# Moving two of three embedding-tower steps in a recommendation kernel: 3, 9, 14 to 4, 9, 13

## The edit

Pair 0's tower stands in step 4 instead of step 3, and pair 2's in step 13 instead of step 14. Pair 1's stays in step 9. The steps that close and park the banks move along. The table of what each round needs and the order of SyncE's loads stay as they are.

```diff
-    TOWER_STEPS = (3, 9, 14)
+    TOWER_STEPS = (4, 9, 13)
```

## What the kernel has to compute

```python
dense_out = jnp.maximum(dense_features @ dw1 + db1, 0.0) @ dw2 + db2
idx = jnp.argmax(sparse_features[:, :, None] == tokenizers[None, None, :], axis=2)
gathered = emb_tables[jnp.arange(7)[None, :], idx]
h = jnp.maximum(jnp.einsum('bfe,feh->bfh', gathered, sw1) + sb1, 0.0)
sparse_out = jnp.einsum('bfh,fho->bfo', h, sw2) + sb2
concat = jnp.concatenate([dense_out, sparse_out.reshape(B, -1)], axis=1)   # B x 256
flattened = jnp.einsum('bi,bj->bij', concat, concat).reshape(B, -1)        # B x 65536
logits = jnp.maximum(flattened @ pw1 + pb1, 0.0) @ pw2 + pb2
return jax.nn.sigmoid(logits).squeeze()
```

## Baseline

| | us |
|---|---|
| time, median of 3 runs | 1441.53 |
| the three runs | 1432.41, 1441.53, 1441.60 |
| time of the profiled execution | 1433.17 |
| its span | 1431.5 |
| TensorE matmul busy | 1425.1 (100%) |
| VectorE busy | 1199.8 (84%) |
| ScalarE busy | 392.3 (27%) |
| GpSimd busy | 78.8 (6%) |

### Profiler output for the unedited kernel

How to read it: one execution, slowest core, us unless ns; L and a number is a source line. 1 busy time by engine, 2 the same in 40 slices (tenths; PEclk the granted TensorE clock), 3 DMA queues, 4 the chain that set the end, 5 groups by cost and what they waited for, 6 DMA issues and landing times.

```text
span 1431.5 us, 15255 instructions
## 1 busy us (share of the span) xinstructions
PE 1425.1 (100%) x6315; PEld 1171.9 (82%) x6315; DVE 1199.8 (84%) x1078; ACT 392.3 (27%) x301; POOL 78.8 (6%) x67
## 2 busy tenths in 40 slices
PE   9999999999999999999999999999999999999999
PEld 6787878888888888888888888888888888888887
DVE  7986988888888888888888888888888888888885
ACT  4423233222222322222232222223223222222321
POOL 6870000000000000000000000000000000000000
PEclk9999999999999999999999999999999999999999
DMA  7572743342242333333234223342322422234420
GB/s 198 144 204 66 226 138 117 105 129 88 93 142 88 118 106 114 103 114 106 88 115 147 89 88 102 107 144 89 115 90 88 135 100 88 92 108 123 147 88 1
DMA packets 69930, 162.49 MB, mean 114 GB/s; under 512 B 12298, under 2 KB 12298, under 8 KB 69902
## 3 DMA queue, kind: packets, MB, share of 16 engines
q1 hardware_dynamic: 67116, 158.74, 34.8%
q0 software_dynamic: 1888, 1.84, 0.7%
q10 hardware_dynamic: 898, 1.60, 0.4%
HBM read 161.10 MB, written 1.05 MB: 113 GB/s over the span
## 4 chain that ended last, share of the span: by engine, by line
PE 99%; DMA 0%; POOL 0%; ACT 0%; DVE 0%; issue 0%; POOLq 0%; DVEq 0%; ACTq 0%
PE psum L924 98%; DMA bias_lane<-in_L_rec_db 0%; PE psum L1047 0%; PE psum L1055 0%; PE psum L1039 0%; PE psum L957 0%; PE psum L1017 0%; PE psum L1005 0%; DVE prod L641 0%; POOL bias_lane L455 0%; DVE tower_in_t L873 0%; ACT x_head L547 0%; ACT w_head L558 0%; POOL bias_lane L457 0%; PE psum L997 0%
## 5 line engine op out<-in xcount | busy, mean ns | idle before, releaser
L924 PE MATMUL psum<-w_head,x_head 128*128 128x512 f32 x2056 | 494.0, 390 | 1.4 <-ACT w_head L558 1.4
L924 PE MATMUL psum<-w_tail,x_head 128*128 128x512 f32 x2056 | 495.1, 390 | 0.0
L924 PE MATMUL psum<-w_head,x_tail 128*128 128x512 f32 x2056 | 493.5, 389 | 0.0
L924 PEld LDWEIGHTS psum<-w_head,x_tail 128*128 128x128 f32 x2056 | 385.7, 188 | 83.0 <-issue 3.3
L924 PEld LDWEIGHTS psum<-w_tail,x_head 128*128 128x128 f32 x2056 | 386.2, 188 | 81.9 <-issue 2.4
L924 PEld LDWEIGHTS psum<-w_head,x_head 128*128 128x128 f32 x2056 | 386.5, 188 | 81.4 <-ACT w_head L558 1.6
L524 ACT CAST w_head<-w_ij 128x1024 fp32r<-128x1024 f32 x128 | 134.6, 1052 | 953.3 <-PE psum L924 953.2
L716 DVE STREAM_SHUFFLE prod<-rows 128x1024 f32<-128x1024 f32 x252 | 327.0, 1354 | 0.0
L697 DVE TENSOR_TENSOR w_tail<-w_ij,w_head 128x1024 fp32r<-128x1024 f32 x128 | 156.3, 1221 | 196.1 <-ACT w_head L524 196.1
L703 DVE TENSOR_TENSOR x_tail<-prod,x_head 128x2048 fp32r<-128x2048 f32 x128 | 293.5, 2293 | 3.9 <-ACT x_head L529 3.9
L728 DVE TENSOR_TENSOR prod<-prod,rows 128x2048 f32<-128x2048 f32 x125 | 288.7, 2309 | 0.0
(11 more groups left out here) (89 smaller groups left out, 84.7 us busy)
## 6 DMA issues: line engine op xcount, KB each, us to landing
w_ij<-in_L_rec_pw SPq DMA_DIRECT2D x257, 256.0 KB, 3.0
w_ji<-in_L_rec_pw SPq DMA_DIRECT2D x119, 512.0 KB, 4.8
rows<-features_dram SPq DMA_DIRECT2D x39, 512.0 KB
w_ji<-in_L_rec_pw SPq DMA_DIRECT2D x15, 256.0 KB, 5.3
rows<-features_dram SPq DMA_DIRECT2D x28, 128.0 KB
tower_in<-in_L_rec_emb_tables,row POOLq DMA_INDIRECT x48, 4.6
features_dram<-feat ACTq DMA_DIRECT2D x3, 256.0 KB, 2.9
w_ji<-in_L_rec_pw ACTq DMA_DIRECT2D x2, 256.0 KB, 6.5
```

The source lines that it names most:

```text
L924: return pe.matmul(psum[:, bank, :], x[:, parity, u, bank * P:(bank + 1) * P], w[:, parity, u, :], start=start, stop=stop)
```

## On the chip

Run time went up by 0.54%.

Over 12 runs each, the kernel with the change took 1442.80 us (1441.28 to 1443.94) and the kernel before 1432.59 us (1432.20 to 1441.60). The ratio is 1.0054, with a 95% interval of 1.0035 to 1.0072: it is slower, by between a third and three quarters of a per cent. The two medians alone lie 10.2 us apart, a ratio of 1.0071. Three of the twelve runs of before took 1441.4 to 1441.6 us and the other nine 1432.2 to 1432.8, and two of those three were among the first three, so that the median printed with the kernel, 1441.53 us, lies 9 us above that of all twelve; what the three lost no trace shows, and it stays open. The profiled execution of before took 1433.17 us.

What follows compares the result with a forecast made beforehand. The prediction took TensorE to bound the kernel and added a 7.6 us wait ahead of step 6 to 1441.5 us, giving 1449.1 us. It predicted 1449 us, range 1439 to 1457.

Steps and rivals of the forecast that it cites:

- the start of the sum: Whole kernel before the change: its time taken as 1441.5 us, to which the predicted loss was added.
- the wait, 7.6 us: Ahead of step 6: TensorE idles about 7.6 us, as the heads come at 96.04 us and are due at 88.42.
- the fall of the clock: Step 6, if the granted clock falls in the idle time: half a step at half speed adds 5.4 us.
- no position of the towers can take time away: Whole kernel: TensorE holds 99% of the chain that ended last, and product matmuls waited only 1.4 us in all.
- the first pair's chain: Store, row loads, spreading, multiplying and heads before step 6: 3.26 us of slack, all moved later by 10.88 us.
- The rival, row loads that land in 4 us: Row loads before step 6: about 4 us instead of 11.7, heads ready by 88.4 us, time stays 1441.5 us.
- nothing gives the wait back: Steps after step 6: VectorE is faster per step than TensorE, so TensorE idles once and every later step shifts.
- The sum, 1441.5 + 7.6 = 1449.1 us: Whole kernel: time before, 1441.5 us, plus 7.6 us of TensorE idling ahead of step 6.

## Afterwards

### Why the prediction was right in its mechanism and off in its numbers

The main cause, shown: TensorE stands still once, 8.5 us long, ahead of step 6, because the features of the first pair come too late. Its tower stands one step later, and the store of its features, the loads of the rows and the products that step 6 needs all move with it, while step 6 stays due at the same time. When the row loads of steps 6 to 9 took other features and so needed no store of that pair, with the towers still in steps 4, 9 and 13, the kernel took 1432.35 us, as before (1432.68), instead of 1442.80.

The step that failed is the start of the sum, 1441.5 us for the kernel before, which measured 1432.59. Two terms were sized wrongly besides: the wait, 7.6 us, measured 8.67, and the fall of the clock, left out of the sum, measured 1.44 in the same trace.

- **That no position of the towers can take time away, as TensorE bounds the kernel.** This held for the places tried. TensorE was already busy for 1425.1 us of 1431.5, and the last pair's move from step 14 to 13 by itself gave 1432.70 us against 1432.68.
- **That the first pair's chain moves by one step of 10.88 us, while step 6 stays due.** This held. From the start of step 3 to the issue of the store it was 63.56 - 52.42 = 11.14 us before and 73.40 - 51.37 = 22.03 us after, 10.89 us more.
- **That TensorE stands still for about 7.6 us ahead of step 6.** The place was right, the size 1.1 us too small: step 6 came 8.67 us late. The prediction took every piece of the chain at its old length. The store took 4.53 us to land instead of 66.51 - 63.56 = 2.95, which is 1.6 us more; from the issue of the row loads to VectorE's first use it was 11.24 us instead of 11.74, 0.5 us less. These two account for the difference. The store was also slower in the three other traces with the tower in step 4 (4.8, 4.5 and 4.3 us) and took 2.9 us in the other one with it in step 3. While it was under way GpSimd's gathers of embedding rows moved 0.11 to 0.13 MB in the four traces with the tower in step 4, and 0.06 MB and nothing in the two with it in step 3; whether that delayed the store was not tried.
- **The rival, row loads that land in 4 us when they start later.** It did not happen: they took 11 us again.
- **That a fall of the clock in the hole would cost 5.4 us, half a step at half speed.** The clock fell, but cost 1.44 us in the trace of the change and 2.87 us in that of the first pair's move alone, since only the first 16 of the step's 48 matmuls ran slow. The prediction left this out of its sum and kept it for the range; it belonged in the sum with a small price. With 64 matmuls of zeros put into the hole the clock stayed at 1.00, and those 16 took 3.91 us instead of 5.23.
- **That nothing gives the wait back.** This held: 8.67 + 1.44 - 1.05 (a start that was faster in this trace) = 9.1 us, and the span ended 9.1 us later. The wait did not come again, as the heads of steps 6 and 7 were begun 103.19 - 94.04 = 9.15 us apart, less than a step's 10.88, but TensorE had no idle time to make it up with.
- **The sum, 1441.5 + 7.6 = 1449.1 us.** This is where the number went wrong most. The start, 1441.53, was the median of the three times at hand; the prediction saw that they lay 9 us apart and let this widen the range only. The profiled execution took 1433.17 us, and the median of twelve runs was 1432.59. From 1433.2, the time of the very execution whose rows made the sum, 7.6 us lead to 1440.8, and with the clock's 1.44 to 1442.2, against 1442.80 measured. Measured from 1432.59 the forecast of 1449 says 16.4 us of loss, and 10.2 came. That it lies no further off than 6 us is in part luck: a start 8.9 us too high stands against a wait 1.1 and a clock 1.4 us too low.

### What to carry to other kernels

A stage that is moved by one step takes with it everything that waits for it, and what counts is the slack of its first consumer: here 3.26 us of slack against a move of 10.88 us, and about two thirds of the 24 us between the tower's last matmul and step 6 lay in two transfers that no busy-time table shows. Read the chain backwards from the consumer: when was its input ready, and when was it due? An idle time of an engine that isn't the bottleneck (VectorE's 6.19 us on the same row loads) is a sign that the chain is already tight. And start the sum from the execution whose trace gave the rows (1433.17 us here), not from a median of three runs that spread over 9 us.

### What the runs showed of the hardware that was not expected

- After an idle stretch of 8.51 us the granted clock of the next 5 us was 0.71, and the first 16 matmuls took 5.23 us; after one of 8.84 us it was 0.50, and they took 6.66 us. Nearly the same hole cost 1.44 us in one execution and 2.87 us in the other. The Trainium skill, in "TensorE: Matmul & The Clock Gate", "What's actually happening", says that the gate follows how busy the array has lately been, with 1.2 GHz when idle and 2.4 GHz when busy, and that the number of slow matmuls changes from run to run; the traces agree, with 0.71 and 0.50 behind the empty hole and 1.00 in the one where it is filled.
- Matmuls of zeros were enough to hold the clock: 64 of them in 7.83 us, and 1.00 in both stretches.
- A store of 256 KB took 2.95 us to land with its tower in step 3 and 4.53 us with it in step 4, ten microseconds later in the program.
